# Queries and output projections of a cross-attention kernel as three f16 products each

## The edit

From the third pair on the queries are three f16 products per block of 128 rows (high by high, high by low, low by high), and so are the seven output projections inside the loop; the last projection, after the loop, stays f32. ScalarE makes the high half of the next Wq and Wo block at the end of steps 18 and 22, VectorE the low half at the start of steps 19 and 23. The transposed output is taken from PSUM in two halves. GpSimd splits the transposed x once, early.

```diff
+WQ_STEP, WO_STEP = 18, 22
# GpSimd, once
+            pool.wait_ge(xt_ready, 1)
+            pool.tensor_copy(xq_hi[:, :, :], xt[:, :, :]).then_inc(xq_split, 1)
+            pool.wait_ge(xq_split, 1)
+            pool.tensor_tensor(xq_lo[:, :, :], xt[:, :, :], xq_hi[:, :, :], ALU.subtract).then_inc(xq_split, 1)
+            pool.wait_ge(xq_split, 2)
             split_tail(1)
# ScalarE, prepare(n, t)
+                if t == WQ_STEP:
+                    act.wait_ge(q_loaded, n * 16 + 32)
+                    act.wait_ge(q_ready, n + 1)
+                    act.activation(wq_hi[:, :, :], q_raw[:, :, :], ACT.Copy, scale=W_SCALE).then_inc(wq_split, 1)
+                if t == WO_STEP:
+                    act.wait_ge(o_loaded, n * 16)
+                    act.wait_ge(x_added, n)
+                    act.activation(wo_hi[:, :], o_raw[:, :], ACT.Copy, scale=W_SCALE).then_inc(wo_split, 1)
# VectorE
+            def query_weights_lo(n):
+                dve.wait_ge(wq_split, n * 2 - 1)
+                dve.scalar_tensor_tensor(wq_lo[:, :, :], q_raw[:, :, :], W_SCALE, wq_hi[:, :, :],
+                                         ALU.mult, ALU.subtract).then_inc(wq_split, 1)
+
+            def output_weights_lo(n):
+                dve.wait_ge(wo_split, n * 2 - 1)
+                dve.scalar_tensor_tensor(wo_lo[:, :], o_raw[:, :], W_SCALE, wo_hi[:, :],
+                                         ALU.mult, ALU.subtract).then_inc(wo_split, 1)
+
             def prepare(n, t, odd):
+                if t == WQ_STEP + 1:
+                    query_weights_lo(n)
+                if t == WO_STEP + 1:
+                    output_weights_lo(n)
                 if t == Q_STEP:
...
             def take_transposed(p):
                 dve.wait_ge(o_transposed, p)
-                dve.tensor_copy(o_norm_t[:, :], kv_b[0][:, 0:N]).then_inc(o_norm_t_ready, 1)
+                if p == PAIRS:
+                    dve.tensor_copy(o_norm_t[:, :], kv_b[0][:, 0:N]).then_inc(o_norm_t_ready, 1)
+                else:
+                    dve.tensor_copy(o_t_hi[:, :], kv_b[0][:, 0:N]).then_inc(o_t_split, 1)
+                    dve.wait_ge(o_t_split, p * 2 - 1)
+                    dve.tensor_tensor(o_t_lo[:, :], kv_b[0][:, 0:N], o_t_hi[:, :], ALU.subtract).then_inc(o_t_split, 1)
...
-                dve.tensor_tensor(xs[:, :, :].rearrange("p h d -> p (h d)"), kv_b[1][:, :],
-                                  xs[:, :, :].rearrange("p h d -> p (h d)"), ALU.add).then_inc(x_added, 1)
+                xs_all = xs[:, :, :].rearrange("p h d -> p (h d)")
+                dve.scalar_tensor_tensor(xs_all, kv_b[1][:, :], 1.0 / W_SCALE, xs_all,
+                                         ALU.mult, ALU.add).then_inc(x_added, 1)
# TensorE, queries(n)
-                for c in range(DC):
-                    ins = pe.matmul(kv_b[1][:, 0:N], q_raw[:, c, :], xt[:, c, :], start=(c == 0), stop=(c == DC - 1))
+                if n < 2:
+                    products = [(q_raw, xt, c) for c in range(DC)]
+                else:
+                    pe.wait_ge(wq_split, n * 2 - 2)
+                    pe.wait_ge(xq_split, 2)
+                    products = [(w, part, c) for c in range(DC)
+                                for w, part in ((wq_hi, xq_hi), (wq_hi, xq_lo), (wq_lo, xq_hi))]
+                for m, (w, part, c) in enumerate(products):
+                    ins = pe.matmul(kv_b[1][:, 0:N], w[:, c, :], part[:, c, :], start=(m == 0), stop=(m == len(products) - 1))
# TensorE, project_output(p)
-                pe.wait_ge(o_norm_t_ready, p)
+                pe.wait_ge(o_t_split, p * 2)
                 wait_values(0, last_values)
-                pe.wait_ge(o_loaded, p * 16)
+                pe.wait_ge(wo_split, p * 2)
                 for h in range(NQ):
-                    ins = pe.matmul(kv_b[1][:, h * D:(h + 1) * D], o_norm_t[:, h * P:(h + 1) * P], o_raw[:, :],
-                                    start=True, stop=True)
+                    tile = slice(h * P, (h + 1) * P)
+                    for m, (part, w) in enumerate(((o_t_hi, wo_hi), (o_t_hi, wo_lo), (o_t_lo, wo_hi))):
+                        ins = pe.matmul(kv_b[1][:, h * D:(h + 1) * D], part[:, tile], w[:, :], start=(m == 0), stop=(m == 2))
```

More of the change, by code:

```diff
@@ L130, in build @@
         o_raw = sb("o_raw", [P, D], F32)
+        wq_hi = sb("wq_hi", [P, DC, P], F16)
+        wq_lo = sb("wq_lo", [P, DC, P], F16)
+        wo_hi = sb("wo_hi", [P, D], F16)
+        wo_lo = sb("wo_lo", [P, D], F16)
+        xq_hi = sb("xq_hi", [P, DC, N], F16)
+        xq_lo = sb("xq_lo", [P, DC, N], F16)
+        o_t_hi = sb("o_t_hi", [P, N], F16)
+        o_t_lo = sb("o_t_lo", [P, N], F16)
         q_nat = sb("q_nat", [P, 2, N], F16)
@@ L218, in build @@
         q_ready, q_taken = sem("q_ready"), sem("q_taken")
+        wq_split, wo_split, xq_split, o_t_split = sem("wq_split"), sem("wo_split"), sem("xq_split"), sem("o_t_split")
         q_padded = sem("q_padded")
@@ L803, in split_queries @@
                     dve.wait_ge(q_stacked, n * 6)
-                dve.tensor_scalar(q_nat[:, 0, :], kv_b[1][:, 0:N], Q_SCALE, None, ALU.mult).then_inc(q_taken, 1)
+                scale = Q_SCALE if n < 2 else Q_SCALE / W_SCALE
+                dve.tensor_scalar(q_nat[:, 0, :], kv_b[1][:, 0:N], scale, None, ALU.mult).then_inc(q_taken, 1)
                 dve.wait_ge(q_taken, n * 2 + 1)
-                dve.scalar_tensor_tensor(q_nat[:, 1, :], kv_b[1][:, 0:N], Q_SCALE, q_nat[:, 0, :],
+                dve.scalar_tensor_tensor(q_nat[:, 1, :], kv_b[1][:, 0:N], scale, q_nat[:, 0, :],
                                          ALU.mult, ALU.subtract).then_inc(q_taken, 1)
@@ L1394, in _ @@
             keep_warm(12, max_b[1])
-            pe.wait_ge(o_norm_t_ready, PAIRS)
+            pe.wait_ge(o_norm_t_ready, 1)
             pe.wait_ge(o_loaded, PAIRS * 16)
```

## The computation

```python
q = heads(x @ Wq)                       # x: layer-normed, 256 x 256
k = heads(context @ Wk)
v = heads(context @ Wv)
scores = jnp.einsum('bhid,bhjd->bhij', q, k) * scale
attn = jax.nn.softmax(scores, axis=-1)
out = jnp.einsum('bhij,bhjd->bhid', attn, v)
out = out.transpose(0, 2, 1, 3).reshape(x.shape[0], x.shape[1], INNER)
return out @ Wo + bo
```

## The kernel as it stood

| | |
|---|---|
| median of 3 runs | 515.77 us (515.54 to 516.84) |
| the profiled execution: its time, its span | 517.41 us, 515.7 us |
| TensorE busy, share of the span | 494.1 us, 96% |
| VectorE busy | 399.1 us, 77% |
| ScalarE busy | 384.0 us, 74% |
| GpSimd busy | 340.6 us, 66% |
| granted clock of TensorE, mean | 0.992 |
| chain of work that ended last | TensorE 86%, VectorE 6% |

### Profiler output for the unedited kernel

One profiled execution on the slowest core, in us unless ns is written; L12 is line 12 of the kernel. 1 busy time (PEld: TensorE's weight loads), 2 busy tenths in 40 slices (PEclk: granted clock), 3 DMA queues, 4 the chain that ended last, 5 costly groups with the idle time before them and its releaser, 6 DMA issues.

```text
span 515.7 us, 15217 instructions
## 1 busy us (share of the span) xinstructions
PE 494.1 (96%) x5766; PEld 385.7 (75%) x5766; DVE 399.1 (77%) x742; ACT 384.0 (74%) x732; POOL 340.6 (66%) x340
## 2 busy tenths in 40 slices
PE   5797999999999999999999999999999999989997
PEld 5355768976888688868886788678867888866776
DVE  5795688778877887788778886889688848768785
ACT  3695877987788778977897789778977899526511
POOL 5695748985899589958995799579956890000110
PEclk9997999999999999999999999999999999999999
DMA  8947641425033413441344124322432230000000
GB/s 214 226 104 182 179 115 26 94 79 123 22 85 93 110 24 82 106 96 29 77 108 95 42 63 112 91 56 62 101 85 64 62 74 2 2 1 2 1 1 22
DMA packets 29423, 40.15 MB, mean 78 GB/s; under 512 B 4912, under 2 KB 14896, under 8 KB 29360
## 3 DMA queue, kind: packets, MB, share of 16 engines
q1 hardware_dynamic: 29360, 39.25, 31.6%
HBM read 13.79 MB, written 0.26 MB: 27 GB/s over the span
## 4 chain that ended last, share of the span: by engine, by line
PE 86%; DVE 6%; DMA 3%; ACT 2%; SPq 1%; issue 1%; POOL 0%; DVEq 0%; ACTq 0%
PE bank L1188 13%; PE bank L1182 12%; PE bank L1263 12%; PE bank L1279 11%; PE bank L1264 11%; PE bank L1222 10%; PE bank L1289 6%; DMA w_hi<-in_ctx_tail 3%; PE bank L1500 2%; DVE max_part L819 2%; PE bank L1441 1%; PE bank L1508 1%; PE bank L1309 1%; PE bank L1161 1%; PE bank L1451 1%
## 5 line engine op out<-in xcount | busy, mean ns | idle before, releaser
L515 POOL TENSOR_TENSOR probs_lo<-probs,probs_hi 128x512 f16<-128x512 f32 x229 | 267.2, 1182 | 79.0 <-ACT probs_hi L600 76.1
L595 ACT ACTIVATE probs<-bank 128x512 f32<-128x512 f32 x256 | 154.6, 604 | 51.2 <-PE bank L1264 41.4
L819 DVE TENSOR_REDUCE max_part<-bank 128x1 f32<-128x512 f32 x256 | 165.8, 684 | 19.0 <-PE bank L1222 19.0
L600 ACT ACTIVATE probs_hi<-bank 128x512 f16<-128x512 f32 x248 | 149.4, 602 | 0.0
L1263 PE MATMUL bank<-q_both,k_st 128*128 128x256 f16 x512 | 127.1, 275 | 1.9 <-DVE q_both L943 0.6
L1264 PE MATMUL bank<-q_both,k_st 128*128 128x256 f16 x512 | 126.7, 274 | 0.0
L1279 PE MATMUL bank<-v,probs_hi 128*128 128x129 f16 x1024 | 99.5, 221 | 0.4 <-ACT probs_hi L600 0.3
L1222 PE MATMUL bank<-k_hi,q_pad 128*128 128x512 f16 x256 | 96.1, 379 | 1.5 <-ACT k_hi L624 1.2
L1279 PEld LDWEIGHTS bank<-v,probs_hi 128*128 128x128 f16 x1024 | 77.0, 98 | 22.9 <-ACT probs_hi L600 0.5
L1289 PE MATMUL bank<-v,probs_lo 128*128 128x65 f16 x1024 | 71.0, 193 | 0.0
L1264 PEld LDWEIGHTS bank<-q_both,k_st 128*128 128x128 f16 x512 | 50.3, 98 | 16.4
(11 more groups left out here) (198 smaller groups left out, 844.1 us busy)
## 6 DMA issues: line engine op xcount, KB each, us to landing
k_st<-k_hi SPq DMA_DIRECT2D x128, 128.0 KB, 2.3
k_st<-k_lo SPq DMA_DIRECT2D x64, 128.0 KB, 2.3
w_raw<-in_w SPq DMA_DIRECT2D x20, 128.0 KB, 2.8
kv_raw<-in_w_kv SPq DMA_DIRECT2D x9, 256.0 KB, 2.7
w_sb<-in_w SPq DMA_DIRECT2D x1, 1280.0 KB, 8.4
q_raw<-in_w_q SPq DMA_DIRECT2D x9, 128.0 KB, 3.2
probs<-in_ctx_main SPq DMA_DIRECT2D x2, 512.0 KB, 6.7
probs<-in_ctx_tail SPq DMA_DIRECT2D x4, 256.0 KB, 8.3
```

The source lines that it names most:

```text
L515: pool.tensor_tensor(probs_lo[:, t % PROBS, :], probs[:, t % PROBS, :], probs_hi[:, t % PROBS, :], ALU.subtract).then_inc(lo_ready, 2 if w ...
L595: act.activation(probs[:, t % PROBS, :], score_b[t % 2][:, :], ACT.Exp).then_inc(probs_ready, 1)
L600: act.activation(probs_hi[:, t % PROBS, :], score_b[t % 2][:, :], ACT.Exp).then_inc(hi_ready, 1)
L819: dve.tensor_reduce(max_part[:, j % 4, j // 4:j // 4 + 1], banks[j % len(banks)][:, :], AX_X, ALU.max).then_inc(max_taken, 1)
```

## Measured

The kernel now needs 0.63% more time.

| | before | with the change |
|---|---|---|
| median (10 runs each) | 515.49 us (513.07 to 516.93) | 518.99 us (516.79 to 519.82) |
| ratio, 95% interval | | 1.0063 (1.0043 to 1.0082) |
| the profiled execution: its time, its span | 517.41, 515.7 us | 518.98, 517.1 us |
| one turn, from a pair's transposes to the next pair's | 52.43 us | 52.87 us |

What follows compares the result with a forecast made beforehand. TensorE was taken to bound the kernel where the change acts. Terms: 515.8 - 1.3 (queries) + 1.4 (projection) + 2.8 (subtractions) = 518.7 us, kept as 518.3 for overlapping waits; 8 in 10 between 514.3 and 523.5.

Steps and rivals of the forecast that it cites:

- the total: Whole kernel: 518.3 us, kept from a sum of 518.7; slower by over 0.3% given chance 0.60.
- The queries were to give back: Queries on TensorE: six half-precision products take about 0.65 us instead of 0.86, 0.21 less for six pairs, 1.3 us back.
- The projection was to lose: Output projection: TensorE stands 0.4 us for the second VectorE step, net loss 0.2 us seven times, 1.4 us.
- The weights' rests: Steps 19 and 23: VectorE subtractions of 0.65 us ahead of a maximum make TensorE stand 0.2 us fourteen times, 2.8 us.
- The slack: Steps 19 and 23: VectorE's spare time taken as 0.45 us in two steps, with only two banks for maxima.

Runs made afterwards that it cites:

- the queries' part alone: Changed kernel with the output projection back in f32 and its transposed output in one copy, queries still three f16 products: 513.85 us, ratio to before 0.9971.

## Review

### Why the total was right and one of its terms was not

The change made the kernel slower, 515.49 to 518.99 us, because VectorE adds the output to x too late for the next pair's queries. VectorE takes the transposed output in two halves where it made one copy, and behind them in its queue come the split of the next pair's value weights (a rounding and a rest) and then the addition. The queries wait for the addition, and TensorE stands for 0.48 us in each of six turns, 2.9 us; a turn goes from one pair's transposes to the next pair's. With the weights' split moved behind the addition, all else as changed, that wait was gone and the kernel took 515.96 us.

- The queries were to give back 0.21 us in each of six turns, 1.3 us, since two f32 products of 256 columns hold TensorE for 0.86 us and six f16 products for 0.65. Right: with the queries' part alone a turn fell by 0.22 us and the kernel took 513.85 us against 515.40. By the Trainium skill ("FP8 and Floating Point Precision", "TensorE Precision Notes") a true f32 product is four passes of the array; the trace agrees, with 0.86 us for two f32 products, 0.43 for one, against 0.11 for one in f16, so three of them in place of one can win a quarter.
- The projection was to lose 0.2 us net each of seven times, as it has to wait for the second half of the transposed output. Right: 0.36 us of standing (0.4 forecast) against 0.19 saved, 0.17 us net, 1.2 us in all seven.
- The weights' rests, the low halves of Wq and Wo that VectorE makes between two maxima in steps 19 and 23, were to make TensorE stand fourteen times for 0.2 us, 2.8 us. This step failed. Their duration was near the 0.65 us assumed, 0.58 and 0.70 us, but they cost nothing: with both cut to one column a turn took 52.86 us against 52.87. The slack was mis-sized. VectorE's idle time between two maxima, 0.45 us, is not the whole of it: a maximum can also come later by as much as it lay ahead of TensorE's next use of its bank. Before, the maximum in question was taken at 395.61 (394.33 + 1.28), and TensorE came back to its bank at 396.30, from its timeline:

```profile
395.65 0.38 PE L1222 MATMUL bank<-k_hi,q_pad 128*128 128x512 f16 x1
396.30 0.38 PE L1222 MATMUL bank<-k_hi,q_pad 128*128 128x512 f16 x1
```

  So there were 0.69 us, and a rest of 0.58 us fits. With the change the same two products stand 0.65 us apart again:

```profile
396.91 0.38 PE L1273 MATMUL bank<-k_hi,q_pad 128*128 128x512 f16 x1
397.56 0.38 PE L1273 MATMUL bank<-k_hi,q_pad 128*128 128x512 f16 x1
```

  while VectorE's timeline shows the rest between the maxima, and the first of the three maxima behind it done near 397.36 (396.70 and a third of 1.97 us, about), still 0.20 us ahead of TensorE at 397.56:

```profile
396.19 0.58 DVE L858 SCALAR_TENSOR_TENSOR wq_lo<-q_raw,wq_hi 128x256 f16<-128x256 f32 x1
396.70 1.97 DVE L843 TENSOR_REDUCE max_part<-bank 128x1 f32<-128x512 f32 x3
```

  The rest of Wo, 0.70 us, keeps the next maximum back for 0.62 (from its start at 403.36 to 403.98), which fits too. The idle time counts for the maxima behind: VectorE now takes them without a pause, and from one subtraction of the values to the next it needs 3.58 us as before (393.74 to 397.32 before, 395.00 to 398.58 with the change). This account of the slack is read from the two traces; the run with both rests cut to one column shows only that they cost nothing.

- Missing was the wait of the queries for the addition. The forecast followed the second half to the projection that reads it, and not to the work behind it in VectorE's queue. Before, the addition ended 0.50 us ahead of the queries (370.72 against 371.22). The second half took 0.46 of that, and the value weights' rounding behind it went from 0.28 to 0.86 us: 1.03 us in all. This missing term, 0.48 us in six turns, is 2.9 us, almost the size of the one that failed, so that the total of 518.3 us came out near 518.99 was in part luck.

The terms as measured: -1.3 + 1.2 + 2.9 = 2.8 us, against 3.5 us between the medians. In the two profiled executions the stretch from the first transposes to the end differs by 2.8 us as well (410.06 us before, 412.83 with the change), so no further loss lies there. The other 0.7 us of the medians is not explained here; the part ahead of the first transposes, 105.64 and 104.27 us in these two, differs from execution to execution by more.

The two waits are not independent. With TensorE's wait for the second half moved to the third product, the projection started at once, but the kernel took 518.87 us: the queries stood for 0.23 us more. Only with the weights' split behind the addition as well did the same edit shorten a turn, from 52.39 to 52.17 us, and the kernel took 514.68 us beside 515.03 before, a gain that the turns show (52.17 against 52.43 us) and the medians do not settle (ratio 0.9958 to 1.0004).

### What to carry to other kernels

When an operation is added to an engine that is not the bottleneck, follow its queue on to the next thing that the bottleneck waits for, not only to the reader of its own output; here that was three operations further on, through a PSUM bank that two products share. Read slack as the time between an engine's delivery and its use, and not from the engine's idle time alone. And a shorter wait ahead of a later one wins nothing until the later one is gone.

### What the runs showed of the hardware

The same VectorE rounding of 256 f32 columns from SBUF to f16 took 0.28 us before and 0.86 us with the change, with its own code unaltered. GpSimd's subtractions, from its timeline after, frame it:

```profile
369.39 1.16 POOL L530 TENSOR_TENSOR probs_lo<-probs,probs_hi 128x512 f16<-128x512 f32 x1
...
370.50 1.21 POOL L530 TENSOR_TENSOR probs_lo<-probs,probs_hi 128x512 f16<-128x512 f32 x1
```

VectorE's rounding was issued at 369.83, 0.44 us into the first of them, and ended at 370.69, 0.14 us after its end at 370.55. Before, it was issued at 368.53, 0.06 us ahead of the end of such a subtraction (367.35 + 1.24), and took 0.28. Two edits moved it to other places. With the weights' split behind the addition it was issued at 370.99 and took 0.37 us, from the timelines of GpSimd and VectorE:

```profile
370.06 1.15 POOL L530 TENSOR_TENSOR probs_lo<-probs,probs_hi 128x512 f16<-128x512 f32 x1
370.99 0.37 DVE L791 TENSOR_SCALAR kv_hi<-kv_raw 128x256 f16<-128x256 f32 x1
```

With TensorE's wait for the second half of the transposed output moved to the third product as well, it was issued at 368.51 and took 0.59:

```profile
367.80 1.15 POOL L530 TENSOR_TENSOR probs_lo<-probs,probs_hi 128x512 f16<-128x512 f32 x1
368.51 0.59 DVE L791 TENSOR_SCALAR kv_hi<-kv_raw 128x256 f16<-128x256 f32 x1
```

In both it ended 0.15 us after GpSimd's subtraction, whenever it had been issued. That fits a turn taken, not a shared rate: the rounding seems to wait for the rest of GpSimd's operation. The Trainium skill ("SBUF — State Buffer", "Who interferes with whom") says that a VectorE `tensor_scalar` can use the port pair that it shares with GpSimd, and that whoever has the pair keeps it for a whole instruction. The traces agree in these times; no run took GpSimd's work away from this place, so the cause of the 0.58 us that the rounding lost is read from them and not tested by itself.
